# A delta net and six transformer layers on one core: the order of the steps in eight engine lists is rewritten

## What was changed

Every step stays, with its instructions; what is rewritten is the order of the steps in all eight lists, and with it the lists of readers behind PE's steps and the starting value of n from which a list counts. In part two the steps of one item on PE still spread over the turns n to n + 3. For most blocks k is now worked on before q. Around `add_attention` and at two places of PE it reads (cut to its core; in full every line of the eight lists is replaced):

```diff
 def layers_dve(e):
-                cosine(e, n - 2, 1, 0)
-                sum_squares(e, n - 2, 1, 0)
-                gate(e, n - 5, 1)
-                sine(e, n - 2, 1, 0)
-                add_attention(e, n - 4)
-                cosine(e, n - 2, 1, 1)
...
+                cosine(e, n, 1, 1)
+                sine(e, n, 1, 1)
+                gate(e, n - 3, 1)
+                add_attention(e, n - 2)
+                cosine(e, n, 1, 0)
+                sine(e, n, 1, 0)
 def layers_act(e):
-                log_sum(e, n - 7, 0)
-                copy_k(e, n - 8, 3)
-                root(e, n - 7, 0)
-                exp_scores(e, n - 8, 1)
-                copy_y(e, n - 9, 3)
...
+                log_sum(e, n - 6, 0)
+                copy_y(e, n - 8, 3)
+                root(e, n - 6, 0)
 def layers_pool(e):
-                normalise_p(e, n - 9, 0)
-                floor_sums(e, n - 8, 0)
-                add_rope(e, n - 8, 0, 1)
-                refine_root(e, n - 8, 0)
-                normalise(e, n - 8, 0, 0)
-                add_rope(e, n - 8, 1, 0)
-                normalise(e, n - 8, 0, 1)
...
+                normalise_p(e, n - 3, 0)
+                add_rope(e, n - 2, 0, 0)
+                floor_sums(e, n - 2, 0)
+                refine_root(e, n - 2, 0)
+                normalise(e, n - 2, 0, 1)
+                normalise(e, n - 2, 0, 0)
+                add_rope(e, n - 2, 1, 0)
 def layers_pe(e):
-                centre_x(e, n - 2, ...)
-                turn_qk(e, n, 0, 0, ...)
-                variance(e, n - 2)
...
+                centre_x(e, n - 2, ...)
+                turn_qk(e, n, 0, 1, ...)
+                turn_qk(e, n, 0, 0, ...)
+                variance(e, n - 2)
 def delta_pe(e):
-                products_pe(e, 2 * n - 2, 2, ...)
-                read_state(e, 2 * n - 2, 1, ...)
-                turn_o(e, 2 * n - 3, 2, ...)
-                turn_plain(e, 2 * n - 1, 0, ...)
-                project_unit(e, 6 * n, 1)
-                level_y(e, 2 * n - 2, 2, 0, ...)
...
+                products_pe(e, 2 * n - 2, 2, ...)
+                output_pe(e, 2 * n - 3, 2)
+                project_unit(e, 6 * n - 1, 3)
+                tokens_qk(e, 2 * n - 1, 1, ...)
+                level_tr(e, 2 * n - 2, 0, 4, ...)
+                level_y(e, 2 * n - 2, 2, 0, ...)
```

More of the change, by code:

```diff
@@ new lines, in delta_pool @@
+                add_parts(e, 6 * n - 6, 3)
+                add_parts(e, 6 * n - 5, 0)
+                unit_minus(e, 2 * n - 3, 1)
+                spread_beta(e, 2 * n - 3, 2)
+                scale_kd(e, 2 * n - 3, 1)
+                add_parts(e, 6 * n - 5, 1)
+                first_turned(e, 2 * n - 3, 1)
+                decay_state(e, 2 * n - 4, 1)
+                norm_qk(e, 2 * n - 3, 2)
+                norm_o(e, 2 * n - 4, 0)
+                add_parts(e, 6 * n - 5, 2)
+                scale_o(e, 2 * n - 4, 0)
@@ new lines, in delta_pool @@
+                add_parts(e, 6 * n - 5, 3)
+                norm_o(e, 2 * n - 4, 1)
+                scale_kd(e, 2 * n - 3, 2)
+                add_parts(e, 6 * n - 4, 0)
+                norm_qk(e, 2 * n - 2, 0)
+                decay_state(e, 2 * n - 4, 2)
+                spread_beta(e, 2 * n - 2, 0)
+                scale_o(e, 2 * n - 4, 1)
+                unit_minus(e, 2 * n - 3, 2)
+                first_turned(e, 2 * n - 3, 2)
+                add_parts(e, 6 * n - 4, 1)
+                add_parts(e, 6 * n - 4, 2)
@@ new lines, in delta_pool @@
+                scale_kd(e, 2 * n - 2, 0)
+                add_parts(e, 6 * n - 4, 3)
+                add_parts(e, 6 * n - 3, 0)
+                decay_state(e, 2 * n - 3, 0)
+                add_parts(e, 6 * n - 3, 1)
+                unit_minus(e, 2 * n - 2, 0)
+                first_turned(e, 2 * n - 2, 0)
+                norm_o(e, 2 * n - 4, 2)
+                add_parts(e, 6 * n - 3, 2)
+                norm_o(e, 2 * n - 3, 0)
+                spread_beta(e, 2 * n - 2, 1)
+                scale_o(e, 2 * n - 4, 2)
@@ L1603, in park_sp @@
+                norm_qk(e, 2 * n - 2, 1)
+                add_parts(e, 6 * n - 3, 3)
+                scale_kd(e, 2 * n - 2, 1)
         def park_sp(e, pr):
@@ L2451, in layers_pool @@
[L2451 to L2459 removed]
+                add_rope(e, n - 3, 2, 1)
+                floor_sums(e, n - 3, 2)
+                add_rope(e, n - 3, 2, 0)
+                subtract(e, n - 4, 3)
@@ new lines, in layers_pool @@
+                normalise_p(e, n - 4, 2)
+                refine_root(e, n - 3, 2)
+                normalise(e, n - 3, 2, 1)
+                normalise(e, n - 3, 2, 0)
+                if n == 3:
+                    late_make_pool(e, 3)
+                add_rope(e, n - 3, 3, 1)
+                floor_sums(e, n - 3, 3)
+                add_rope(e, n - 3, 3, 0)
+                normalise_p(e, n - 4, 3)
+                refine_root(e, n - 3, 3)
+                normalise(e, n - 3, 3, 1)
+                subtract(e, n - 3, 0)
@@ L2461, in build @@
+                add_rope(e, n - 2, 1, 1)
+                refine_root(e, n - 2, 1)
+                subtract(e, n - 3, 2)
         block = ctx.enter_context(nc.Block())
```

1167 lines of the change are left out of this document (555 added, 612 removed).

## The computation

```python
def reference(x, ...):                           # x: 8 sequences x 512 tokens x 128
    x = x + gated_delta_net(layernorm(x))        # 12 heads, key 64, value 128
    x = x + ffn_stack(layernorm(x))              # six layers, below

def step(S, (q, k, v, b, g)):                    # gated delta net, token by token
    S = S * exp(g)
    S = S + outer(k, (v - k @ S) * b)
    return S, q @ S

for i in range(6):
    x = attn_layer(shift_tokens(x), ...) + x     # 16 heads of 64, window 32, rotary, l2-normed q and k
    x = ffn_layer(shift_tokens(x), ...) + x      # layernorm, W1, a * gelu(gate), W2
```

## The kernel as it stood

| | us |
|---|---|
| median of three runs (4993.32 to 5000.01) | 4995.91 |
| the profiled execution | 4991.32 |
| its span | 4989.3 |
| PE busy (share of the span) | 4718.8 (95%) |
| DVE, ACT, POOL busy | 3812.4, 3165.9, 3909.4 |

### Profiler output for the unedited kernel

How to read it: one execution, slowest core, us unless ns; L and a number is a source line. 1 busy time by engine, 2 the same in 40 slices (tenths; PEclk the granted TensorE clock), 3 DMA queues, 4 the chain that set the end, 5 groups by cost and what they waited for, 6 DMA issues and landing times.

```text
span 4989.3 us, 226955 instructions
## 1 busy us (share of the span) xinstructions
PE 4718.8 (95%) x99180; PEld 3419.3 (69%) x99180; DVE 3812.4 (76%) x5109; ACT 3165.9 (63%) x4833; POOL 3909.4 (78%) x3744
## 2 busy tenths in 40 slices
PE   5999999999999869999999999999999999999998
PEld 3778777887778736666666666666666666666665
DVE  3777777777777668788888888888888888888885
ACT  3676767677767545666666666666666666666664
POOL 2777777777777578888888888888888888888884
PEclk6999999999999979999999999999999999999999
DMA  1000000000000012322232222322232223223222
GB/s 50 3 4 4 8 4 3 8 4 3 4 8 4 21 29 68 81 68 62 67 89 68 67 60 68 81 68 66 64 88 61 68 68 90 63 64 85 64 72 61
DMA packets 154831, 238.83 MB, mean 48 GB/s; under 512 B 42746, under 2 KB 53368, under 8 KB 152952
## 3 DMA queue, kind: packets, MB, share of 16 engines
q1 hardware_dynamic: 153848, 224.32, 17.2%
HBM read 24.96 MB, written 4.19 MB: 6 GB/s over the span
## 4 chain that ended last, share of the span: by engine, by line
PE 77%; DVE 7%; POOL 6%; issue 5%; ACT 3%; SPq 0%; DVEq 0%; DMA 0%; POOLq 0%; ACTq 0%
PE banks L170 64%; PE banks L174 13%; DVE arena L2242 2%; DVE arena L2241 2%; DVE arena L2193 1%; POOL arena L2397 1%; POOL arena L2367 1%; POOL arena L1448 1%; POOL arena L1470 0%; POOL arena L2404 0%; ACT arena L985 0%; POOL arena L1453 0%; ACT L986 0%; ACT arena L962 0%; DVE arena L1248 0%
## 5 line engine op out<-in xcount | busy, mean ns | idle before, releaser
L170 PE MATMUL banks<-arena 64*32 64x64 f32 (+6 forms) x92652 | 4028.1, 248 | 207.6 <-DVE arena L2242 54.4
L170 PEld LDWEIGHTS banks<-arena 64*32 64x32 f32 (+3 forms) x92652 | 2708.2, 132 | 1256.7 <-issue 842.3
L2367 POOL TENSOR_TENSOR arena<-arena 128x1024 f32<-128x1024 f32 x384 | 951.9, 2479 | 9.5 <-DVE arena L2193 9.0
L174 PE MATMUL banks<-arena 128*128 128x128 f32 x6528 | 901.7, 279 | 59.8 <-POOL arena L2397 32.6
L174 PEld LDWEIGHTS banks<-arena 128*128 128x128 f32 x6528 | 734.1, 142 | 309.3 <-issue 239.6
L2397 POOL TENSOR_TENSOR arena<-arena 128x1024 f32<-128x1024 f32 x384 | 750.1, 1959 | 21.9
L2184 DVE TENSOR_TENSOR arena<-banks,arena 128x1024 f32<-128x1024 f32 x384 | 469.1, 1222 | 239.6 <-ACT arena L1991 238.1
L1991 ACT ACTIVATE arena<-banks 128x1024 f32<-128x1024 f32 x384 | 392.5, 1022 | 319.7 <-PE banks L170 319.5
L2404 POOL TENSOR_TENSOR arena<-arena 128x1024 f32<-128x1024 f32 x192 | 366.2, 1907 | 208.6 <-DVE arena L2232 208.6
L2193 DVE TENSOR_TENSOR arena<-banks,arena 128x512 f32<-128x512 f32 x768 | 481.4, 673 | 4.8 <-POOL arena L2367 4.8
L1197 DVE SCALAR_TENSOR_TENSOR arena<-banks,arena 128x256 f32<-128x256 f32 x768 | 368.4, 480 | 150.1 <-ACT arena L962 117.3
(11 more groups left out here) (133 smaller groups left out, 4783.6 us busy)
## 6 DMA issues: line engine op xcount, KB each, us to landing
arena<-arena SPq DMA_DIRECT2D x1152, 128.0 KB, 2.4
arena<-arena SPq DMA_DIRECT2D x672, 64.0 KB, 2.0
arena<-in_Wqkv SPq DMA_DIRECT2D x6, 1536.0 KB, 6.8
arena<-in_Wo SPq DMA_DIRECT2D x6, 512.0 KB
outT<-arena SPq DMA_DIRECT2D x4, 512.0 KB, 3.2
arena<-outT SPq DMA_DIRECT2D x8, 256.0 KB, 4.3
outT<-arena SPq DMA_DIRECT2D x8, 256.0 KB, 2.7
arena<-in_W SPq DMA_DIRECT2D x6, 341.0 KB
```

The costliest lines, as they stand in the source:

```text
L170: return e.matmul(o, lhsT, rhs, start=start, stop=stop, skip_group_check=True)
L174: return e.transpose(o, i, mat["ident"][0:n, 0:n])
L2367: e.tensor_tensor(T1, T1, T2[i], ALU.add).then_inc(sg(f"g_rope{i}"), 1)
```

## Measured

The kernel now needs 1.6% less time.

The changed kernel took 4914.85 us in the median (4909.69 to 4920.57) where the kernel before took 4997.96 (four runs; the three shown ahead gave 4995.91): a ratio of 0.9838 (95%: 0.9825 to 0.985). The profiled execution has a span of 4918.5 us, 70.8 less than that of before.

What follows compares the result with a forecast made beforehand. PE, working 95%, was taken as the bound, leaving 270 us idle to win. The profiled 4991.3 us less 52.1, with 0 for delta net and ends, gives 4939.2, as a median 4944; own range 4925 to 4965, wide range 4898 to 4985.

Steps and rivals of the forecast that it cites:

- the clean delta net: Rival in the delta net: the longer spread takes all its waits, less 41.5 us, time 4902; chance 0.13.
- The wait of `centre_x` goes: Layers: add_attention directly behind the gate removes PE's wait for L2242 whole, 1.16 us an item, minus 52.1 us.
- The case taken as the dearer one: Layers: L2242 meets the first normalise and ends at 3029.5, with 1.8 us still in hand before PE wants it.
- The rival that the wait only moves: Layers: both add_attention halves meet large POOL instructions; gain 15 us, time 4981, or nothing won, 4996; chance 0.14.
- The other 31.6 us of idle time in the layers stay as they are: Steady layers: PE's idle time beyond the 52.1 us wait, 31.6 of 83.7 us, was put at no change, 0.
- The bound named for it: Layers' remaining idle time: a new wait of 0.3 us an item would cost 48 times 0.3, 14 us.
- The delta net, 0: Delta net: all 164 steps of a turn placed anew, the largest wait as likely to stay as go; 0 us.
- The bound of 41.5 us: Delta net: most that could be won, all of PE's idle time there, minus 41.5 us.
- an order can win PE's idle time and no more: Whole kernel: matmuls stay, so a new order can win only PE's idle time, 270 us in all.
- The rival of a losing delta net: Delta net: level_y too close to products_pe at all six items of a turn; plus 96 us, time 5040; chance 0.13.
- the absence of L1489: Sign in PE's delta net waits: no line for unit_minus (17.2 us before) would mean the rival where all waits go.
- The ends, 0: Where the layers begin and at the end: idle 42.3 and 22.5 us unchanged, 0, with 10 us either way.

Runs made afterwards that it cites:

- e3: Kernel before the change with one line moved: add_attention directly behind the gate, ahead of the sine of block 1; 4935.42 us, 0.9893.
- e4: Changed kernel with add_attention moved behind the cosine and sine of q that followed it; 5139.76 us, 1.0303.
- e11: Changed kernel with POOL's rotary-table preparation split in halves and 19 semaphore-looking PE instructions an item from the seventh, behind long matmuls only; 4871.13 us, 0.9748.
- e9: Changed kernel again, unchanged, on another chip; 4923.75 us, 0.985.
- e2: Only the new delta net lists, with the layer lists of the kernel before; 4958.39 us, 0.9943.
- e5: Kernel before with one POOL delta net step moved: unit_minus of the waiting item ahead of an add_parts and a scale_kd; 4988.53 us, 0.999.
- e7: Changed kernel with 19 semaphore-looking PE instructions added an item (2560), behind project_rows and project_values, and 117 ahead of the layers; 5015.16 us, 1.0042.
- e8: Same as e7 but with 77 instead of 117 added instructions ahead of the layers; 5013.36 us, 1.004.

## Afterwards

### Why the prediction came out as it did

The time lies in the range, and the direction is right; 52 us of gain were forecast, and 71 were measured between profiled executions, 83 between medians. But 4914.85 lies outside the forecast's own range of 4925 to 4965, which had the chance of 0.60. It lies inside the wide range because that took in the clean delta net, a rival with a chance of 0.13, whose case came nearly true. Two terms were off, in opposite ways, and that they partly cancel is luck.

*The wait of `centre_x` goes*: right, with its mechanism. 54.4 us became 2.2, L2241 starts at the gate's end, and e3 shows that the one line does it. The case taken as the dearer one, L2242 behind a `normalise`, did not come about: DVE was first, and POOL's small instructions waited 0.9 us for it. The rival that the wait only moves had its condition (POOL large at both halves) nowhere in after; e4 shows that such a wait does come back, though its price there has the late start and the clock in it.

*The other 31.6 us of idle time in the layers stay as they are*: this step failed, and the term of 52.1 came out at 37.6 from the first `norm_x` to the last. The step from `scores` to `centre_x` is 1.23 us shorter in each item, but the mean of an item less the least of every step grew by 0.44 us, from 1.26 to 1.70. From 1900 to 4750 us the gaps ending in "issue" account for 0.25 of this (23.4 us in 43.7 items before, 34.8 in 44.2 after) and the waits for `normalise` behind the five preparations of a layer for 0.16 (2.6 and 9.6 us). The bound named for it, a new wait of 0.3 us an item for 14 us, was the right size, and the value taken was the wrong end. Wrong was also that the gaps ending in "issue" can't be won: e11 wins most of them (7.9 us beside 34.2 in e9), though by added instructions and not by the order.

*The delta net, 0*: the term that was furthest off; 37.7 us in the profile, e2 by itself 0.57%. The choice was wrong: the place of the largest wait looked alike in both lists, and the wait went all the same. Nor was the place worth much: e5 shows 4 us for it by itself. A view that was missing is POOL in windows of 10 us; its mean over the stretch hid a stretch of 30 us in which it never paused. The bound of 41.5 us held, but not for the reason given: the idle time of a turn fell by 1.6 us, from 3.0 to 1.4, and the turn by 3.1, so that half of the gain came out of time that the profile counts as busy (20.9 us less in all). That an order can win PE's idle time and no more was therefore wrong too. The rival of a losing delta net fell: L1489 left the waits. By the prediction's own sign, the absence of L1489, it was the rival of a clean one, with half of the idle time gone and 37.7 of its 41.5 us won.

*The ends, 0*: 4.0 us more between the two parts and the first `norm_x`, 0.5 at the end; inside the 10 us.

### What to carry to other kernels

Before an order is costed, look at each engine in windows as short as the chain that waits: an engine at 74% can be full for a third of a turn, and then moving one step only passes the wait on. A two-input VectorE operation on SBUF is best placed where GpSimd has small instructions; one line was worth 1% here. And when a fully unrolled loop has dense bursts of small instructions, its time can depend on where the borders of its code pieces fall: count the instructions of a turn, and make them a multiple of a piece once the quiet place is known. At a bad place the same filling lost 2% here (e7 and e8 against after).

### What the runs showed of the hardware that was not expected

PE's "issue" gaps were code loading, without exception: every gap of over 0.25 us in the steady layers (26 in before, 39 in after, 65 in e7, 5 in e11 inside 1900 to 4750 us) ended 1.1 to 1.7 us behind a 16 KB piece of instructions, and at the same three places of a piece of 256. The transfer of a piece took 1.1 us in the median (0.9 to 1.5 for most), and in e7 the gap inside the `scores` of block 1 cost some 2 us in every item. The two largest gaps of after came while another queue held nearly all of the DMA engines: 4.44 us at 2052.84, with 93.8% from 2047.2 to 2052.2 us, and 2.92 us with the 92.4% shown above. Others had no such company: the next four, 1.2 to 1.6 us, came with the other queues silent in the 1.5 us before the piece had landed.

```profile
2052.84 4.15 PE L170 MATMUL banks<-arena 64*64 64x32 f32 x13 [4.44 <-issue]
```

```profile
q1 hardware_dynamic: 750, 1.75, 93.8%
```

An instruction that only looks at a set semaphore cost PE nothing measurable behind long matmuls (e11), but 0.11 us each where a hundred of them stood in a row: the row ahead of the layers runs from 1718.6 to 1731.6 us in e7 (119 with the two beside them) and from 1718.0 to 1726.7 in e8 (79).
